# Moving every ninth id scatter of a graph layer kernel from stage 1 to the head of stage 2

**Trace summary.** One profiled execution on the slowest core, in us unless ns is written; L12 is line 12 of the kernel. 1 busy time (PEld: TensorE's weight loads), 2 busy tenths in 40 slices (PEclk: granted clock), 3 DMA queues, 4 the chain that ended last, 5 costly groups with the idle time before them and its releaser, 6 DMA issues. The chain is left out here.

```text
span 2863.9 us, 48776 instructions
## 1 busy us (share of the span) xinstructions
PE 2505.2 (87%) x12271; PEld 2107.4 (74%) x12271; DVE 2064.5 (72%) x5707; ACT 1715.5 (60%) x3449; POOL 1715.9 (60%) x1599
## 2 busy tenths in 40 slices
PE   6888888789999999999999997788887887788877
PEld 5766777568888888888888885677776776666666
DVE  6777877568888888888888886455555555456665
ACT  5777777546666666666666663566666665534444
POOL 4655555477767676767667672555555555446664
PEclk8999999889999999999999998889899898899999
DMA  7666766332444444444443435788888885344443
GB/s 222 205 205 199 214 206 209 104 120 74 156 160 149 155 151 150 149 150 149 149 157 142 164 139 197 283 309 298 301 301 299 302 300 213 131 130 127 133 133 92
DMA packets 242978, 531.73 MB, mean 186 GB/s; under 512 B 53856, under 2 KB 141177, under 8 KB 231442
## 3 DMA queue, kind: packets, MB, share of 16 engines
q1 hardware_dynamic: 182434, 459.36, 45.6%
q0 software_dynamic: 59808, 70.24, 8.5%
q10 hardware_dynamic: 592, 0.54, 0.1%
HBM read 340.23 MB, written 286.84 MB: 219 GB/s over the span
## 5 line engine op out<-in xcount | busy, mean ns | idle before, releaser
L1473 POOL DMA_INDIRECT x1d_table<-x1r,slot x392 | 384.0, 979 | 335.0 <-issue 321.5
L1020 POOL DMA_INDIRECT ar<-sum_table,idx x392 | 467.0, 1191 | 177.6 <-issue 96.7
L1067 ACT ACTIVATE r<-pair,bnC,bnA 128x512 f32<-128x512 f32 x392 | 306.0, 781 | 379.1 <-PE pair L1268 341.1
L1697 PE MATMUL pair<-Ws,h1T 128*128 128x256 f32 x1568 | 423.7, 431 | 116.4 <-DVE orr L1605 106.7
L1697 PEld LDWEIGHTS pair<-Ws,h1T 128*128 128x128 f32 x1568 | 336.8, 221 | 179.4 <-issue 123.8
L1175 DVE CAST rH<-r 128x512 fp32r<-128x512 f32 x392 | 383.3, 978 | 94.4 <-ACT r L1067 74.9
L1605 DVE SCALAR_TENSOR_TENSOR orr<-pair,x1r 128x1024 f32<-128x1024 f32 x98 | 119.9, 1224 | 319.2 <-DMA e_bc<-dst_table 166.8
L836 PE MATMUL bank<-hr 128*128 128x257 f32 (+1 forms) x1568 | 308.5, 351 | 46.0 <-issue 35.5
L836 PEld LDWEIGHTS bank<-hr 128*128 128x128 f32 x1568 | 275.4, 208 | 83.5 <-issue 40.0
L1284 PE MATMUL bank<-rH,W2h 128*128 128x512 f32 (+1 forms) x784 | 305.2, 389 | 1.8 <-ACT yr L1081 1.8
L1284 PE MATMUL bank<-rL,W2h 128*128 128x512 f32 (+1 forms) x784 | 305.3, 389 | 0.0
(11 more groups left out here) (246 smaller groups left out, 5350.1 us busy)
## 6 DMA issues: line engine op xcount, KB each, us to landing
xr<-in_x SPq DMA_DIRECT2D x186, 512.0 KB
xy_kept<-xy_table SPq DMA_DIRECT2D x57, 1024.0 KB
x_table<-x1r SPq DMA_DIRECT2D x97, 512.0 KB
out<-orr SPq DMA_DIRECT2D x97, 512.0 KB
xy_table<-xr SPq DMA_DIRECT2D x89, 512.0 KB
xy_table<-yr SPq DMA_DIRECT2D x89, 512.0 KB
xyr<-xy_table SPq DMA_DIRECT2D x32, 1024.0 KB
sum_table<-e_tot SPq DMA_DIRECT2D x99, 128.0 KB
```

The costliest lines, as they stand in the source:

```text
L1020: pool.indirect_dma_start(ar[0:p, s, j, :], None, sum_table[:, :], bass.IndirectOffsetOnAxis(ap=idx[0:p, s, j:j + 1], axis=0), bounds_chec ...
L1067: act.activation(r32[:, m, 0:n], z_ps[m][:, 0:n], ACT.Relu, bias=bnC[:, m:m + 1], scale=bnA[:, m:m + 1]).then_inc(r_kept, 1)
L1473: pool.indirect_dma_start(x1d_table[:, :], bass.IndirectOffsetOnAxis(ap=slot[0:p, part, s * T + j:s * T + j + 1], axis=0), x1r[0:p, s, j, ...
L1697: last = pe.matmul(tile_of(pair[2], j)[0:p, :], h1T[:, s, c, j * p:j * p + p], Ws[:, c, :], start=c == 0, stop=c == KC - 1)
```

**Old kernel.**

| what | value |
|---|---|
| time, median of 3 | 2867.09 us (2864.54 to 2867.28) |
| the profiled execution's own time; its span | 2865.64 us; 2863.9 us |
| PE, DVE, ACT, POOL busy, share of the span | 87%, 72%, 60%, 60% |
| DMA | 531.73 MB, mean 186 GB/s |
| granted TensorE clock, mean | 0.935 |
| POOL busy, DMA share, 300 to 360 us | 34.70 us of 60, 0.72 |
| PE busy, 600 to 660 us | 57.12 us of 60 |
| SyncE's issue of the `ids` load | at 566.04 us |
| GpSimd's first instruction of stage 2 | at 572.00 us |

**Reference program.**

```python
batch0 = jnp.zeros((50000,), jnp.int32)
h = relu(layernorm(x))                          # x: (50000, 256)
# layer 0
msg = relu(h[src] + edge_attr)                  # 12500 edges, sorted by dst
agg = zeros_like(h).at[dst].add(msg)
z = (h + agg) @ W1 + b1                         # 256 -> 512
z = relu(batchnorm(z))                          # mean and variance over all nodes
y = z @ W2 + b2                                 # 512 -> 256, then graph norms, relu
x = x + (h + relu(graph_norm(y)))
# layer 1
h = relu(layernorm(x))
x = x + relu(h @ W + segment_sum((h @ M)[src], dst, 50000))
```

**Change tried.** The id scatters of the edge tiles 8, 17, ..., 98 (11 of 99) are left out of stage 1's GpSimd program and issued at the head of stage 2's. There GpSimd waits until they have landed, loads `id_table` into `ids` itself, waits for that load, and then begins its rounds. SyncE no longer loads `ids` at the end of stage 1. The tile `spot` is kept past stage 1.

```diff
+        spot = sb("spot", [P, ET], I32)
...
+        LATE_IDS = range(8, ET, 9)
...
# SyncE, end of stage 1
-                sp.wait_ge(ids_clear, 16)
-                sp.wait_ge(ids_set, 1)
-                sp.dma_start(ids[:, 0:COLS], id_table.rearrange("(p t) a -> p (t a)", t=COLS)).then_inc(ids_in, 16)
-                sp.wait_ge(ids_in, 16)
...
# GpSimd, stage 1, edge(t)
-                    pool.indirect_dma_start(id_table[:, :],
-                                            bass.IndirectOffsetOnAxis(ap=spot[:, t:t + 1], axis=0),
-                                            index[:, t, 3:4], None,
-                                            bounds_check=P * COLS - 1, oob_is_err=False).then_inc(id_out[s], 16)
+                    if t not in LATE_IDS:
+                        pool.indirect_dma_start(id_table[:, :],
+                                                bass.IndirectOffsetOnAxis(ap=spot[:, t:t + 1], axis=0),
+                                                index[:, t, 3:4], None,
+                                                bounds_check=P * COLS - 1, oob_is_err=False).then_inc(id_out[s], 16)
...
                 for s in range(EU):
-                    pool.wait_ge(id_out[s], 16 * (-(-(ET - s) // EU)))
-                pool.memset(ids[:, COLS:], NO_ROW).then_inc(ids_set, 1)
+                    pool.wait_ge(id_out[s], 16 * sum(t not in LATE_IDS for t in range(s, ET, EU)))
+                pool.memset(ids[:, COLS:], NO_ROW)
...
# GpSimd, stage 2, ahead of its rounds
+                for t in LATE_IDS:
+                    pool.indirect_dma_start(id_table[:, :],
+                                            bass.IndirectOffsetOnAxis(ap=spot[:, t:t + 1], axis=0),
+                                            index[:, t, 3:4], None,
+                                            bounds_check=P * COLS - 1, oob_is_err=False).then_inc(late_ids, 16)
+                pool.wait_ge(late_ids, 16 * len(LATE_IDS))
+                pool.dma_start(ids[:, 0:COLS], id_table.rearrange("(p t) a -> p (t a)", t=COLS)).then_inc(ids_in, 16)
+                pool.wait_ge(ids_in, 16)
                 rounds(pool, step, WHOLE - 2, NU, NPEEL, NG - WHOLE + 2 + 2)
```

More of the change, by code:

```diff
@@ L271, in gnn_kernel @@
         sum_out = [sem(f"sum_out{s}") for s in range(EU)]
-        ids_set = sem("ids_set")
-        ids_in = sem("ids_in")
         est_done = sem("est_done")
@@ L328, in gnn_kernel @@
             apart = sb("apart", [P, CW], scope=scope)
-            spot = sb("spot", [P, ET], I32, scope=scope)
             parts = sb("parts", [P, 4, ET], I32, scope=scope)
@@ L916, in stays @@
             return is_int(k) and k < KEPT
+        late_ids = sem("late_ids")
+        ids_in = sem("ids_in")
         x2_in = [sem(f"x2_in{s}") for s in range(NU)]
```

**Forecast.** ScalarE's release of gather buffers, not GpSimd, was taken to bound stage 1, and TensorE to be over 90% busy behind stage 2's head. Sum: 2867 + 17.5 (later stage 2) - 4 (stage 1) = about 2880 us, range 2869 to 2888 us.

**Effect.** New time over old: 1.0026, so close to no change.

| kernel | median us | ratio to the kernel before, 95% interval |
|---|---|---|
| before, in the same runs | 2865.22 (2856.97 to 2873.09) | |
| changed | 2871.7 (2865.49 to 2881.44) | 1.0026 [1.0017, 1.0035] |

The change makes the kernel slower by 0.26%, 7.4 us (0.0026 x 2865.22), with an interval of 4.9 to 10.0 us.

A forecast was written before the change was run, and what follows sets the result against it.

The forecast's parts named there:

- slower by over 0.2%: Whole kernel: predicted outcome with chance 0.81, against 0.13 for within 0.2% and 0.06 for faster.
- strongest case for the other side: Stage 1 gathers stall the whole pipeline, returning all 14.6 us, and quieter queues shorten the new prologue to 8 us: 2860 us.
- The head of stage 2: Start of stage 2's GpSimd program: scatters, landing and id load add 19 us; stage 2 starts 17 to 18 us later.
- the batch norm's chain: Stage 2's head: this chain hides only some 1.4 us of the 19 us, as VectorE's second add already waited for a gather.
- SyncE's id load: Stage 1's end: removing this load gives almost nothing, as TensorE's sequencer released ScalarE's first work of stage 2.
- Stage 1's gain: Edge tiles: 11 scatters spare GpSimd 14.6 us, mostly turned into longer waits for ScalarE; 4 us gained.

**Why the prediction was right, and where its sum was off.**

**The main cause.** The changed kernel is 7.4 us slower (interval 4.9 to 10.0 us) because the 11 scatters, the wait for them and the id load stand where nothing hides them, at the head of stage 2, for 17.95 us of GpSimd, and delay the first hidden-layer matmul by 18.8 us against ScalarE's first work of the stage. With that head alone, and all scatters also in their old place, the kernel took 2861.18 us beside 2838.75 us for the kernel before, a ratio of 1.0080 [1.0057, 1.0102], 16 to 29 us slower. Most of that cost, about 15 us, comes back in stage 1, where GpSimd's issue of indirect DMAs paces the edge tiles.

**The direction and the range.** Forecast were 2880 us, 2869 to 2888 us, and slower by over 0.2% as the likeliest. Measured were 2871.7 us and 0.26%. The direction was right; the slowdown is a little over half of what was forecast. The forecast's strongest case for the other side had two halves: all 14.6 us come back in stage 1, and the new head shrinks to 8 us. By the runs the first half came true and the second didn't, so the direction held by a smaller margin than the sum had it.

**The head of stage 2: right.** Forecast: 14.6 us of scatters, 1.4 us for their landing, 3 us for the load, 19 us in all, of which 17 to 18 us come through. The trace shows 17.95 us, with 1.40 us for the landing and 0.59 + 2.09 us for the load. The expectation that the batch norm's chain wouldn't hide it held, and the trace shows a path beside the gathers. The forecast had named its first step, SyncE's x loads that wait for the blank tile which GpSimd clears. What it had not named is what follows: ScalarE's norm of group 1 waits for that load (26.00 us), and the batch norm's square root stands behind that norm, so that the chain itself comes late.

**SyncE's id load: right.** It gives nothing when it leaves stage 1's end: ScalarE's first work of stage 2 is still released by TensorE's sequencer, after 6.42 us idle, where it was 6.44 us.

**Stage 1's gain: the term that was mis-sized.** The forecast said that GpSimd doesn't bound stage 1, since it waited 126.7 us for ScalarE to free gather buffers, so that of 14.6 us spared only 4 us would come through. That fell; about 15 us came through. The kernel with the new head alone was 0.80% slower and the changed kernel 0.26%, which leaves 0.54%, 15 us, with about 7 us to either side. A second pair agrees. With the 11 scatters moved to stage 1's end the ratio was 1.0011; with 11 scatters there that write nothing, and none taken out of the loop, it was 1.0062 [1.0040, 1.0083]; that is 0.51%, 14.5 us, for taking them out, if real and empty scatters cost the same there; these two ran on different chips, and the uncertainty is about the same.

Work added to the loop says the same. With 11 empty scatters put back in the old places the ratio went from 1.0011 to 1.0075, 18 us. With 33 empty ones more in the loop the kernel took 1.0199 [1.0167, 1.0231] of the time before, 1.4 to 2.0 us for each. So a scatter in the edge loop costs all of its 1.33 us, and by the last run more.

By the start of the last gather, 526.8 us with the 11 taken out against 535.4 to 541.9 us with all in place, 9 to 15 us came through. The head's 18.8 us less any of these is 4 to 10 us; measured were 4.9 to 10.0 us.

**What was misread.** A wait between two engines that go round a ring of buffers isn't slack of the one that waits. GpSimd waited for ScalarE, but ScalarE in turn waited before its copy of the summed tile, for TensorE's semaphore that came late while GpSimd issued (next paragraph). With 33 empty scatters more this wait was 105.8 us between 40 and 480 us; in four kernels with the old loop, the kernel before among them, it was 66.9 to 82.5 us. The 11 scatters fewer of the change don't show in it (77.5 us). GpSimd's own wait took up hardly any of the work: 105.4 us with 33 more, 107.5 to 120.2 us in those four.

**How GpSimd's issue holds up the others: by semaphores that come late.** At stage 1's end GpSimd has no gather left to issue, and the others work on the last tiles. With 11 scatters there that write nothing, the last copy of a summed tile (e_tot) came 28.8 us after the last gather; with 14 memsets there, 14.5 us of GpSimd as well, 15.3 us, as with nothing there (15.0 us). So it is GpSimd's DMA instructions and not its being busy. While they ran, ScalarE waited 4.60 and 5.96 us before e_tot, TensorE 1.65 us before its matmuls, and VectorE 1.7 to 3.6 us before it scaled a tile's reciprocals (er), each for the semaphore of an instruction that had long ended: TensorE's sum had ended 5.16 us before its semaphore changed, VectorE's reciprocal 2.82 us before. The edge loop of the kernel before shows the same between 40 and 500 us. Of TensorE's instructions that ended while GpSimd ran a row of indirect DMAs (with pauses under 0.6 us), 100 of 120 had their semaphore change over 0.5 us later (median of the 120: 2.26 us), of VectorE's 120 of 319, of ScalarE's none of 98. With no indirect DMA for 1 us before their end it was none of 47, of 224 and of 136. This holds for the changes that can be matched to an instruction; the trace lacks a part. TensorE's ends are modelled by the profile, but with no indirect DMA none of its changes was late. As far as these records tell, ScalarE is held up only because it waits for the others' semaphores, and GpSimd then waits for ScalarE. What in an indirect DMA keeps the semaphores of TensorE and VectorE back, and not ScalarE's, stays open.

The Trainium skill, in SBUF — State Buffer, section "Who interferes with whom", says that a VectorE instruction with two SBUF inputs contends with a GpSimd instruction that reads SBUF, and not with one that only writes it. The waits here aren't of that kind, though er has two SBUF inputs: what it waited for was the semaphore of the reciprocal ahead of it, which has one, and TensorE's semaphores were the latest. What that rule costs by itself, no run here shows.

**What to carry to other kernels.**

Work that moves out of a loop must land where something hides it: a stage's head is the worst place, since every engine's first step hangs on it, also through small things such as a cleared tile. Before calling an engine's idle time slack, add work to it that does nothing else (here a scatter with all rows out of range) and see whether the idle time shrinks. Idle time of GpSimd isn't free for indirect DMAs: 14 us of them at stage 1's end held up the other engines by 13.5 us, about as much as they took, while 14.5 us of memsets left these engines alone. (That kernel was still 6 to 15 us slower, as the memsets ran past the 11.6 us of idle time and the id load waited for their end.) Where a profile shows waits that no instruction ended, see whether GpSimd was issuing indirect DMAs.

**What the runs showed of the hardware that was not expected.**

- An indirect DMA whose 128 row numbers are all out of range takes GpSimd as long as a real one: 0.98 us and 0.30 us of issue, against 1.02 and 0.31 us.
- While GpSimd issues indirect DMAs, the semaphores of TensorE and VectorE come late, and ScalarE's don't: in the edge loop, 100 of 120 and 120 of 319 over 0.5 us after the instruction's end, against none of 98. Beside GpSimd memsets at stage 1's end all came within 0.31 us.
- A run of 11 indirect DMAs made the last edge tiles of the other engines go at about 7.5 us for each, where they go at 1.4 to 3.1 us beside memsets.
- Each additional indirect DMA in the edge loop costs 1.5 us by the gathers' starts and 1.7 us (1.4 to 2.0) by the kernel's time, more than the 1.33 us it takes on GpSimd.
